# Products of constants between TensorE's work in a graph attention kernel, and a ring of two bank pairs in place of three

## The chip, the core and the metric

The kernel runs on one core of a Trainium2 chip. The metric is the time of one execution on the device in microseconds; lower is better. Engines are named as in the profile: PE is TensorE, DVE VectorE, ACT ScalarE, POOL GpSimd, SP SyncE.

## What is computed

Two graph networks one after the other on 1250 nodes of 512 features and 20000 edges. The first is a GATv2 layer with 8 heads and a four times wider GELU network, the second three rounds of degree-normalised convolution. The part around the change, cut from the reference:

```
xl = (x @ Wl).reshape(-1, HEADS, C);  xr = (x @ Wr).reshape(-1, HEADS, C)
h = leaky_relu(xl[src] + xr[dst], NEG_SLOPE)
e = einsum('ehc,hc->eh', h, att)                       # the score stage
ex = exp(e - segment_max(e, dst)[dst]);  alpha = ex / denom[dst]
out = segment_sum(alpha[..., None] * xl[src], dst)     # the sum stage
x = x + out;  h = gelu(norm(x) @ W1 + b1) @ W2 + b2    # the network
```

## The kernel before

Everything is hand-ordered: one program per engine, and semaphores between them. The stages in order of time:

1. **Projections and sort (0 to 221 us).** Nodes are normalised and projected in 10 blocks of 128. Between the steps of the projections (`projections`, L609, advanced step by step) TensorE does the two passes of a radix sort of the edges by target: `digit_sums` (L655) and `pick` (L643, matmuls of one-hot rows at L650), which follow batches of one-hots that DVE makes at L1312 to L1322.
2. **Score stage (228 to 521 us).** The sorted edges lie in 88 pairs of tiles (NG = 88, a tile is 128 edges). Per pair n: POOL issues two indirect gathers of 128 rows of `left_table` (L568), at most DEPTH = 6 pairs ahead of `sources_kept`; ACT (`seed`, L999) copies the gathered rows into a pair of PSUM banks (L1006), then 16 columns of them to `source_linear` (L1007, which raises `sources_kept`); PE (`add_right`, L694) adds the target rows with four matmuls of a one-hot (L701) and does two small ones into bank 7 (L710); DVE reads the bank pair, applies the relu and the weights (L1493, which frees the pair), and reduces (L1495). The bank pairs form a ring, ZRING = 3: pair n uses banks 2(n mod 3) and 2(n mod 3)+1, and `seed(n)` waits until DVE has read pair n-3. Every two pairs, PE spreads target numbers into bank 6 (`spread_local`, L691, ahead of the even pair's `add_right`) and ACT turns them into the one-hots (`target_hots`, L991 and L996). ACT's order is seed(even), target_hots, seed(odd). Ahead of the stage PE primes the ring's banks with a product of constants, 128x512 of fp16 (L717).
3. **Softmax (521 to 554 us).** Transposes on PE (L729, L739), two tiny products (L732, L734), scans on DVE, exp on ACT.
4. **Sum stage (554 to 827 us).** The 88 pairs again: DVE weights the gathered rows, PE sums them (L755, L756, banks 0 to 3) and counts edges (L766, banks 5 to 7).
5. **Network (827 to 1070 us).** `turn_rows` (L772) transposes the first three blocks, ACT and DVE split them (L913, L1064, L1615), then `hidden_product` (L784, L793) and `output_product` (L796, L807, banks 2 to 5) alternate.
6. **Convolutions (1070 to 1294 us).** L847 and L863 on PE.

Of the kernel before, what the change touches and what calls it, by code (L numbers as in the profile page):

```python
# [14 lines left out]
P = 128  # L15
# [37 lines left out]
def build(nc, ins, out):  # L53
# [25 lines left out]
    DEN = 2 * HEADS + 2  # L79
    SPLITS = 2  # L80
    TW = D + HEADS
    ZRING = 3
    QUAD = 2 * PAIR
    LINEAR_TILES = 512 // (2 * HEADS)
    COUNT_AT = 5 * 512
# [11 lines left out]
    with ExitStack() as ctx:  # L97
        sem = lambda n: ctx.enter_context(nc.semaphore(n))
        count = lambda n: Count(sem(n))
# [7 lines left out]
        bank = ctx.enter_context(nc.psum_tensor("bank", [P, 8, 512], F32))  # L107
# [73 lines left out]
        iota_node = plan.take(NP, dt=FP16)  # L181
# [163 lines left out]
        def advance(program, steps):  # L345
            for _ in range(steps):
                next(program, None)
# [255 lines left out]
        def tensor(t):  # L603
            def turn(rows_ap, psum, done):
                for k in range(KC):
                    ins_ = t.transpose(bank[:, psum, k * P:(k + 1) * P], rows_ap[:, k * P:(k + 1) * P], ident[:, :])
                ins_.then_inc(*done.up())

            def projections():  # L609
                def turn_block(b):  # L610
                    t.wait_ge(twice_normed.sem, b + 1)
                    if b < 2:
                        t.wait_ge(columns_ready.sem, 1)
                    else:
                        t.wait_ge(trans_ready.sem, b - 1)
                    turn(x_in[:, b, :], b % 2, x_turned)
                turn_block(0)
                yield
                for b in range(NB):
                    if b + 1 < NB:  # L620
                        turn_block(b + 1)
                        yield
                    for side, w in enumerate((w_left, w_right)):
                        t.wait_ge(trans_ready.sem, b + 1)
                        t.wait_ge(d_w[side], 16)
                        if b:
                            t.wait_ge(rows_kept.sem, 2 * (b - 1) + side + 1)
                        for k in range(KC):
                            ins_ = t.matmul(bank[:, 2 + side, :], trans[b % 3][:, k, :], w[:, k, :], start=(k == 0), stop=(k == KC - 1))  # L629
                            if k < KC - 1:  # L630
                                yield
                        ins_.then_inc(*projected.up())
                        if side == 0:
                            yield
                    t.wait_ge(att_folded.sem, 2)
                    if b >= 2:
                        t.wait_ge(tile_ready.sem, 2 * (b - 1))
                    for k in range(KC):
                        ins_ = t.matmul(bank[:, 4 + b % 2, 0:2 * HEADS], trans[b % 3][:, k, :], wa[:, k, :, :].rearrange("p i h -> p (i h)"), start=(k == 0), stop=(k == KC - 1))
                    ins_.then_inc(*att_projected.up())  # L640
                    yield

            def pick(nth, out_rows, width):  # L643

                for j in range(EJ - SHARE):
                    n, at = nth * BATCHES + j // BATCH, (j % BATCH // QUARTET, j % QUARTET)
                    if j % BATCH == 0:
                        t.wait_ge(batch_hot.sem, n + 1)
                    for psum, rows in ((6, pick_dst[n % 3]), (7, pick_src[n % 2])):
                        ins_ = t.matmul(bank[0:out_rows, psum, 0:width], rows[R0, at[0], 0:out_rows, at[1]], pick_col[n % 2][R0, at[0], 0:width, at[1]],  # L650
                                        start=(j == 0), stop=(j == EJ - SHARE - 1))
                    if j % BATCH == BATCH - 1:
                        ins_.then_inc(*picked.up())
# [7 lines left out]
            t.wait_ge(constants.sem, 1)  # L661
            t.wait_ge(d_vectors, 16 * len(vector_rows))
            t.transpose(bank[:, 7, 0:VECTORS], columns_in[0:VECTORS, :], ident[0:VECTORS, 0:VECTORS]).then_inc(*vectors_turned.up())
            projecting = projections()
            advance(projecting, COUNT_STEPS)
            digit_sums(LOW)
            advance(projecting, LOW_STEPS)
            pick(0, EP, EJ)
            advance(projecting, HIGH_STEPS)
            digit_sums(HIGH)  # L670
# [13 lines left out]
            def spread_local(m):  # L684
                if m == 0:
                    t.wait_ge(halves_ready.sem, 1)
                else:
                    t.wait_ge(hot_t_ready.sem, m)
                for q in range(QUAD // P):
                    c = QUAD // P * m + q  # L690
                    ins_ = t.matmul(bank[:, 6, q * P:(q + 1) * P], local_half[:, c:c + 1].broadcast_to([P, P]), ident_half, start=True, stop=True)  # L691
                ins_.then_inc(*local_spread.up())

            def add_right(n):  # L694
                at = t.value_load(block_of[0:1, n:n + 1], min_val=0, max_val=NB - 1)
                t.wait_ge(hot_t_ready.sem, n // 2 + 1)
                t.wait_ge(seeded.sem, n + 1)
                for i in range(2):
                    mine = hot_t[n // 2 % 2][:, (n % 2 * 2 + i) * P:(n % 2 * 2 + i + 1) * P]
                    for part in (xr_hi, xr_lo):  # L700
                        ins_ = t.matmul(bank[:, 2 * (n % ZRING) + i, :], mine, part[:, bass.ds(at, 1), :].rearrange("p b n -> p (b n)"),  # L701
                                        start=False, stop=(part is xr_lo), skip_group_check=True)
                ins_.then_inc(*rows_added.up())
                for i in range(2):
                    c = 2 * n + i
                    mine = hot_t[n // 2 % 2][:, (n % 2 * 2 + i) * P:(n % 2 * 2 + i + 1) * P]
                    if c % LINEAR_TILES == 0 and c:
                        t.wait_ge(targets_kept.sem, c // LINEAR_TILES)
                    at_column = c % LINEAR_TILES * 2 * HEADS
                    ins_ = t.matmul(bank[:, 7, at_column:at_column + 2 * HEADS], mine,  # L710
                                    linear[:, bass.ds(at, 1), :, :].rearrange("p b w h -> p (b w h)"), start=True, stop=True, skip_group_check=True)
                ins_.then_inc(*linear_added.up())
            spread_local(0)
            t.wait_ge(keys_copied.sem, 1)
            t.wait_ge(tile_ready.sem, 2 * NB)
            for k in range(2 * ZRING):
                ins_ = t.matmul(bank[:, k, :], iota_node[:, 0:P], iota_node[:, 0:512], start=True, stop=True)  # L717
# [14 lines left out]
            t.matmul(bank[H8, 6, 0:4 * SG], is_head[:, :], ends, start=True, stop=True).then_inc(*ends_summed.up())  # L732
            t.wait_ge(carries_laid.sem, 1)
            t.matmul(bank[:, 6, 128:128 + 2 * SG], to_rows[:, :], carry_rows[H8, :], start=True, stop=True).then_inc(*carries_spread.up())  # L734
            for k0, k1 in PARTS:
                t.wait_ge(shifted_down.sem, SK)
                t.wait_ge(exp_ready.sem, k1)
                for k in range(k0, k1):
                    ins_ = t.transpose(flat[:, k * P:(k + 1) * P], turned[:, k * P:(k + 1) * P], ident[:, :])  # L739
                ins_.then_inc(*exp_turned.up(k1 - k0))  # L740


            for n in range(NG):
                w, psum = weighted[n % 2], 2 * (n % 2)
# [15 lines left out]
                for i in range(2):  # L760
# [3 lines left out]
                    for at in range(0, NP, 512):  # L764
                        end = min(NP, at + 512)
                        ins_ = t.matmul(flat[:, COUNT_AT + at:COUNT_AT + end], low_hot[n // 2 % 2][:, :, c % QUARTET], code_hot[c % 4][:, at:end],  # L766
                                        start=(c == 0), stop=(c == NC - 1), skip_group_check=True)
# [4 lines left out]
            def turn_rows(b):  # L772
                t.wait_ge(normed.sem, b + 1)
                if b < 2:
                    t.wait_ge(sums_added.sem, NG)
                else:
                    t.wait_ge(rows_moved.sem, b - 1)
                turn(rows2[b % 2], 6 + b % 2, rows_turned)
# [5 lines left out]
            def hidden_product(n):  # L784
                s, (g, f) = n % 2, steps[n]
                cols, slot = cols_of(g), g % 2
                t.wait_ge(w1_lo_ready.sem, n + 1)
                t.wait_ge(rows_lo.sem, GROUPS[g][-1] + 1)
                if n >= 2:
                    t.wait_ge(gelu_done.sem, n - 1)  # L790
                terms = [(a, b, k) for a, b in three((w1_hi[s], w1_lo[s]), (turned_hi[slot], turned_lo[slot])) for k in range(KC)]
                for i, (a, b, k) in enumerate(terms):
                    ins_ = t.matmul(bank[:, s, 0:cols], a[:, k, :], b[:, k, 0:cols], start=(i == 0), stop=(i == len(terms) - 1))  # L793
                ins_.then_inc(*hidden_done.up())

            def output_product(n):  # L796
# [10 lines left out]
                        ins_ = t.matmul(bank[0:rows, 2 + q, :], a[:, q * P:q * P + rows], w, start=(f == 0 and i == 0), stop=(f == FC - 1 and i == 2))  # L807
                ins_.then_inc(*output_done.up())

            for b in GROUPS[0]:  # L810
                turn_rows(b)
            hidden_product(0)
            for n in range(LAST_STEP):
                if n in TURN_AT:
# [1074 lines left out]
```

## Time and profile before

| | |
|---|---|
| median of 3 runs | 1290.31 us (1283.88 to 1298.33) |
| the profiled execution | 1296.28 us |
| its span, first to last instruction | 1294.0 us |
| granted PE clock over the span | 0.901 of full speed |
| PE, DVE, ACT, POOL busy | 83%, 80%, 52%, 34% of the span |

The 2.3 us between the profiled execution's time and its span lie outside the instructions. A granted clock of 1.00 is 2.4 GHz, 0.50 is 1.2 GHz; a value between is a mean over a stretch that had both.

### The profile page before, as it was taken

What the parts mean: (1) busy time and instruction counts of PE and PEld (TensorE: products, weight loads), DVE (VectorE), ACT (ScalarE), POOL (GpSimd) and SP (SyncE); (2) the same over time, 40 slices, a digit from 0 to 9 for tenths busy, and PEclk for the clock granted to TensorE, in tenths of its full rate; (3) what the DMA queues carried; (4) which work ended last, traced back from release to release, by engine and by line L of the source; (5) the groups of instructions that cost most, each with busy time, mean ns of one, the idle gap of its engine ahead of it and who ended that gap; (6) DMA issues with size and microseconds to landing.
All of it is one profiled execution on the core that took longest, in us unless ns stands there. A gap on an engine that the chain in (4) does not pass through costs nothing.

```text
span 1294.0 us, 15548 instructions
## 1 busy us (share of the span) xinstructions
PE 1072.8 (83%) x4827; PEld 798.3 (62%) x4847; DVE 1029.2 (80%) x1458; ACT 677.2 (52%) x1257; POOL 443.6 (34%) x412
## 2 busy tenths in 40 slices
PE   3989988465656565189999999699999999999998
PEld 2477455354445454145555545389888888889896
DVE  8999998586768678899999999885776778583934
ACT  4601200465645556268888888767655674342420
POOL 2071072665556564267666777000002100000000
PEclk9989888776777677589999999899999999999999
DMA  5000001655656566256666667400001202001002
GB/s 185 34 10 14 25 10 38 182 162 154 169 151 173 155 171 131 74 157 187 191 193 189 183 191 178 156 2 17 9 1 34 63 2 76 5 1 41 1 1 81
DMA packets 43433, 122.81 MB, mean 95 GB/s; under 512 B 7838, under 2 KB 8626, under 8 KB 43352
## 3 DMA queue, kind: packets, MB, share of 16 engines
q0 software_dynamic: 29184, 93.81, 27.0%
q1 hardware_dynamic: 14168, 27.98, 6.7%
q8 instruction: 44, 0.72, 0.2%
q14 instruction: 37, 0.30, 0.1%
HBM read 116.13 MB, written 5.59 MB: 94 GB/s over the span
## 4 chain that ended last, share of the span: by engine, by line
PE 58%; DVE 15%; ACT 13%; another core or an unknown queue 6%; issue 6%; DMA 1%; SPq 1%; ACTq 1%; DVEq 0%
PE bank L847 10%; PE bank L755 8%; PE bank L807 8%; PE bank L793 8%; PE bank L863 7%; PE bank L766 6%; PE bank L650 5%; ACT bank L1006 3%; PE bank L701 3%; ACT counts L1033 2%; ACT arena L991 2%; ACT hot_t L996 2%; DVE counts L1248 2%; ACT hot L920 1%
## 5 line engine op out<-in xcount | busy, mean ns | idle before, releaser
L568 POOL DMA_INDIRECT arena<-left_table,arena x352 | 364.0, 1034 | 246.8 <-issue 96.7
L701 PE MATMUL bank<-xr_hi,hot_t 128*128 x176 | 102.7, 584 | 121.2 <-ACT bank L1006 83.9
L755 PE MATMUL bank<-arena,hot 128*128 128x512 f32 x352 | 177.4, 620 | 4.0 <-DVE den_parts L1583 4.0
L1493 DVE SCALAR_TENSOR_TENSOR arena<-bank,arena 128x1024 f32<-128x1024 f32 x88 | 107.8, 1225 | 75.2 <-PE bank L701 42.5
L847 PE MATMUL bank<-counts_r,ns 128*128 128x512 f32 (+2 forms) x720 | 137.1, 349 | 0.0
L847 PEld LDWEIGHTS bank<-counts_r,ns 128*128 128x128 f32 x720 | 125.6, 188 | 10.4
L1033 ACT ACTIVATE counts<-bank 128x1280 f32 x88 | 108.9, 1238 | 40.9 <-issue 22.6
L701 PEld LDWEIGHTS bank<-xr_hi,hot_t 128*128 128x128 f32 x176 | 45.9, 261 | 131.3 <-issue 125.2
L991 ACT ACTIVATE arena<-bank,minus_own 128x512 f32<-128x512 f32 x44 | 30.2, 687 | 173.9 <-remote 73.5
L766 PE MATMUL bank<-arena 128*128 128x512 bf16 (+1 forms) x508 | 109.9, 349 | 7.7 <-DVE arena L1591 3.8
L1495 DVE TENSOR_REDUCE arena<-arena 128x16 f32<-128x1024 f32 x88 | 107.4, 1220 | 3.0
L1579 DVE TENSOR_TENSOR arena<-arena 128x1024 f32<-128x1024 f32 x88 | 107.3, 1219 | 0.0
L560 POOL DMA_INDIRECT moved<-counts x32 | 57.7, 1802 | 129.9 <-DVE counts L1297 61.7
L756 PE MATMUL bank<-den_parts,hot 128*128 128x18 f32 x176 | 101.9, 579 | 0.0
L650 PE MATMUL bank<-arena 125*125 125x160 f16 (+1 forms) x576 | 89.8, 332 | 12.8 <-DVE arena L1316 12.7
L650 PEld LDWEIGHTS bank<-arena 125*125 125x125 f16 (+1 forms) x576 | 74.8, 156 | 28.0 <-DVE arena L1316 16.2
L1006 ACT ACTIVATE bank<-arena 128x1024 f32<-128x1024 f32 x88 | 89.6, 1018 | 4.0 <-PE bank L717 2.7
L1591 DVE TENSOR_SCALAR arena<-arena 128x1280 bf16<-128x1280 f16 x176 | 90.1, 555 | 1.0 <-remote 0.6
L701 PE MATMUL bank<-xr_lo,hot_t 128*128 x176 | 90.9, 516 | 0.0
L766 PEld LDWEIGHTS bank<-arena 128*128 128x128 bf16 x528 | 52.6, 117 | 59.5 <-ACT counts L1033 17.7
L592 POOL CAST counts_r<-counts 128x1280 fp32r<-128x1280 f32 x10 | 13.2, 1316 | 202.3 <-issue 170.9
L629 PE MATMUL bank<-arena 128*128 128x512 f32 x160 | 75.7, 625 | 0.8 <-ACT arena L913 0.8
(248 smaller groups left out, 2201.6 us busy)
## 6 DMA issues: line engine op xcount, KB each, us to landing
arena<-left_table,arena POOLq DMA_INDIRECT x352
arena<-in_x_dram SPq DMA_DIRECT2D x18, 256.0 KB, 4.8
arena<-in_L_gnn_W_dram SPq DMA_DIRECT2D x8, 512.0 KB
arena<-in_L_gnn_W_dram SPq DMA_DIRECT2D x2, 1536.0 KB, 10.7
arena<-in_L_gnn_W_dram SPq DMA_DIRECT2D x3, 1024.0 KB, 5.2
left_table<-arena SPq DMA_DIRECT2D x10, 260.0 KB, 2.0
out_dram<-state SPq DMA_DIRECT2D x9, 256.0 KB
arena<-in_L_gnn_Wl_dram SPq DMA_DIRECT2D x1, 1024.0 KB, 9.3
```

The costliest lines, as they stand in the source:

```text
L568: g.indirect_dma_start(out=gathered[n % DEPTH][:, i, :], out_offset=None, in_=left_table, in_offset=bass.IndirectOffsetOnAxis(ap=src_of[:, ...
L650: ins_ = t.matmul(bank[0:out_rows, psum, 0:width], rows[R0, at[0], 0:out_rows, at[1]], pick_col[n % 2][R0, at[0], 0:width, at[1]], start=( ...
L701: ins_ = t.matmul(bank[:, 2 * (n % ZRING) + i, :], mine, part[:, bass.ds(at, 1), :].rearrange("p b n -> p (b n)"), start=False, stop=(part ...
L755: t.matmul(bank[:, psum, :], as_float(hot[c % 4]), w[:, i, :], start=(i == 0), stop=(i == 1))
L766: ins_ = t.matmul(flat[:, COUNT_AT + at:COUNT_AT + end], low_hot[n // 2 % 2][:, :, c % QUARTET], code_hot[c % 4][:, at:end], start=(c == 0 ...
L793: ins_ = t.matmul(bank[:, s, 0:cols], a[:, k, :], b[:, k, 0:cols], start=(i == 0), stop=(i == len(terms) - 1))
L847: ins_ = t.matmul(bank[:, SUM_BANKS[part][k], 0:n], lhs, rhs, start=(s == 0 and half == 0), stop=(s == NB - 1 and half == 1))
L1006: a.activation(bank[:, at:at + 2, :], gathered[n % DEPTH][:, :, 0:D], ACT.Copy).then_inc(*seeded.up())
L1033: a.activation(counts[:, :, bass.ds(at * P, P)], flat[:, COUNT_AT:COUNT_AT + NP].rearrange("p (b n) -> p b n", n=P), ACT.Copy).then_inc(*c ...
L1493: v.scalar_tensor_tensor(y, bank[:, at:at + 2, :], 0.0, over(att_relu, 1, 2), ALU.max, ALU.mult).then_inc(*rows_weighted.up())
L1495: v.tensor_reduce(sc, y.rearrange("p i (h c) -> p (i h) c", c=C), AX.X, ALU.add).then_inc(*pair_scored.up())
L1579: v.tensor_tensor(w.rearrange("p i (h c) -> p i h c", c=C), gathered[s][:, :, 0:D].rearrange("p i (h c) -> p i h c", c=C), over(weights[:, ...
```

## The change

A helper issues products of two constants (`iota_node`, fp16, 128x128 times 128x512) into a bank that nobody reads. It has no semaphore: it waits for nothing and nobody waits for it; it only occupies PE's in-order stream. It is called with

- 3 products (bank 6) ahead of the projections, right behind the transpose of the vectors;
- 6 (bank 7) ahead of the first `pick`;
- 1 (bank 4) at the end of each of the 88 `add_right`;
- 5 (bank 4) behind the carries of the softmax, and 5 ahead of the sum stage;
- 7 ahead of the network's first `turn_rows`, 2 behind each of three, 3 ahead of the first `hidden_product` (bank 4).

That is 123 products. To free bank 4 in the score stage the ring has two bank pairs in place of three; the priming loop at L716 then covers 4 banks, not 6.

```diff
-    ZRING = 3
+    ZRING = 2
+
+    SPARE = 4
@@ tensor
+            def keep_busy(psum, count):
+
+                for _ in range(count):
+                    t.matmul(bank[:, psum, :], iota_node[:, 0:P], iota_node[:, 0:512], start=True, stop=True)
+
@@
             t.transpose(bank[:, 7, 0:VECTORS], columns_in[0:VECTORS, :], ident[0:VECTORS, 0:VECTORS]).then_inc(*vectors_turned.up())
+            keep_busy(6, 3)
             projecting = projections()
             advance(projecting, COUNT_STEPS)
             digit_sums(LOW)
             advance(projecting, LOW_STEPS)
+            keep_busy(7, 6)
             pick(0, EP, EJ)
@@ add_right
                 ins_.then_inc(*linear_added.up())
+                keep_busy(SPARE, 1)
@@
             t.matmul(bank[:, 6, 128:128 + 2 * SG], to_rows[:, :], carry_rows[H8, :], start=True, stop=True).then_inc(*carries_spread.up())
+            keep_busy(SPARE, 5)
             for k0, k1 in PARTS:
@@
                 ins_.then_inc(*exp_turned.up(k1 - k0))
+            keep_busy(SPARE, 5)
@@
+            keep_busy(SPARE, 7)
             for b in GROUPS[0]:
                 turn_rows(b)
+                keep_busy(SPARE, 2)
+            keep_busy(SPARE, 3)
             hidden_product(0)
```

## Rows read from the trace of the kernel before

**Rows 1.** The page: granted PE clock in tenths, in 40 slices of 32.35 us

```profile
PEclk9989888776777677589999999899999999999999
```

**Rows 2.** Busy time by stage: score, sums' head, sums, network's head, first product

```profile
core 0: us, PE busy (x) PEld busy (x) DVE busy (x) ACT busy (x) POOL busy (x), PEclk, DMA share, GB/s
...
228.00:521.00 293.00, 167.52 (x701) 137.88 (x699) 214.81 (x180) 161.06 (x268) 168.63 (x179) 0.71 0.60 161
554.00:560.00 6.00, 5.50 (x11) 2.52 (x13) 4.93 (x8) 0.00 (x0) 5.00 (x4) 0.50 0.39 98
560.00:827.00 267.00, 259.57 (x1027) 137.56 (x1044) 250.67 (x389) 227.07 (x431) 176.21 (x160) 1.00 0.64 178
827.00:842.00 15.00, 3.50 (x14) 2.14 (x12) 13.73 (x29) 11.37 (x23) 0.00 (x0) 0.60 0.83 297
842.00:848.70 6.70, 6.62 (x25) 6.65 (x26) 4.36 (x8) 3.43 (x5) 0.00 (x0) 0.63 0.01 4
```

**Rows 3.** Groups of the score stage (228 to 521): count, busy, mean ns, idle before, releaser

```profile
L568 POOL DMA_INDIRECT arena<-left_table,arena x179 | 171.3, 957 | 124.7 <-ACT counts L1007 66.8 <-issue 57.9
L1493 DVE SCALAR_TENSOR_TENSOR arena<-bank,arena 128x1024 f32<-128x1024 f32 x88 | 107.8, 1225 | 75.2 <-PE bank L701 42.5 <-remote 28.1 <-issue 2.4
L991 ACT ACTIVATE arena<-bank,minus_own 128x512 f32<-128x512 f32 x43 | 29.6, 687 | 114.3 <-remote 73.5 <-PE bank L691 28.6 <-issue 12.3
```

**Rows 4.** Busy time of one cycle of the score stage and of its gather burst

```profile
382.70:403.10 20.40, 11.42 (x48) 9.43 (x48) 14.67 (x12) 11.43 (x20) 11.37 (x12) 0.75 0.56 158
...
387.00:403.00 16.00, 9.91 (x46) 8.19 (x44) 12.22 (x10) 7.75 (x14) 10.32 (x11) 0.81 0.70 199
```

**Rows 5.** Timeline of that cycle: start, duration, instruction, idle before and its releaser

```profile
376.92 0.61 PE L691 MATMUL bank<-arena 128*128 128x128 bf16 x4
...
382.66 0.69 ACT L991 ACTIVATE arena<-bank,minus_own 128x512 f32<-128x512 f32 x1 [6.45 <-remote]
...
387.66 1.23 DVE L1493 SCALAR_TENSOR_TENSOR arena<-bank,arena 128x1024 f32<-128x1024 f32 x1 [2.40 <-PE bank L701]
...
390.18 1.22 DVE L1493 SCALAR_TENSOR_TENSOR arena<-bank,arena 128x1024 f32<-128x1024 f32 x1
...
390.92 1.01 ACT L1006 ACTIVATE bank<-arena 128x1024 f32<-128x1024 f32 x1
```

**Rows 6.** The chain that ended last: that cycle, and a later `hidden_product`

```profile
385.49 2.07 PE bank L701 x4
...
387.78 0.48 PE bank L691 x4
...
391.12 1.19 PE bank L701 x4
...
850.78 2.10 PE bank L793 x12
```

**Rows 7.** Clock in stretches of that cycle: the column behind POOL's

```profile
379.30:382.70 3.40, 0.20 (x3) 0.11 (x1) 2.31 (x2) 0.04 (x1) 1.10 (x2) 1.00 0.74 219
382.70:389.50 6.80, 4.01 (x14) 3.36 (x15) 4.25 (x4) 4.68 (x8) 2.94 (x4) 0.50 0.24 63
```

**Rows 8.** Timeline of PE: products of constants, and waits where products are put

```profile
18.23 1.94 PE L606 MATMUL bank<-ident,arena 128*128 128x128 f32 x8 [4.49 <-ACT columns L983]
...
73.64 8.60 PE L650 MATMUL bank<-arena 125*125 125x160 f16 x57 [5.98 <-DVE arena L1316]
...
225.52 2.74 PE L717 MATMUL bank<-arena 128*128 128x512 f16 x6 [1.29 <-DVE counts L1470]
...
554.22 2.05 PE L755 MATMUL bank<-arena,hot 128*128 128x512 f32 x2 [4.03 <-DVE den_parts L1583]
...
842.08 1.62 PE L793 MATMUL bank<-turned_hi,w_hi 128*128 128x384 f32 x4 [3.08 <-DVE turned_lo L1615]
```

**Rows 9.** Busy time of two stretches of the first `pick`, at either clock

```profile
73.60:78.60 5.00, 4.96 (x34) 4.85 (x35) 4.76 (x5) 0.00 (x0) 4.39 (x3) 0.50 0.05 1
83.40:88.40 5.00, 4.96 (x34) 4.83 (x35) 4.77 (x5) 0.00 (x0) 4.15 (x3) 1.00 0.05 1
```

## What to expect of the change


> **What bounds the kernel now.** I read the page first, then busy time by stage, then the groups, the timeline and the chain of waits of the score stage. Most of the kernel is set by a nearly full PE: in the sum stage it is busy 259.57 of 267 us at clock 1.00, with DVE at 250.67 beside it [rows 2]. The slices show where PE's clock is low: from about 220 to 560 us and around 840 us [rows 1]. The score stage is the long one: 293 us, PE busy 167.52, DVE 214.81, clock 0.71 [rows 2]. Nobody is full there, so a chain of waits sets it.
>
> That stage runs in cycles. Between 382.7 and 403.1 there are 12 gathers, so 6 pairs, in 20.4 us, 3.4 us a pair [rows 4]. In the good part of a cycle DVE sets the pace: its L1493 follow each other at 387.66 and 390.18, 2.52 us apart [rows 5]. At that pace 6 pairs would take 15.1 us, so about 5.3 us a cycle are lost, and over the stage 293 - 88 x 2.5 = 73 us. Where they are lost the timeline shows: PE's spreading matmuls are recorded from 376.92 for 0.61 us, but ACT's L991, which waits for nothing else than them, starts at 382.66, after 6.45 us idle with the releaser "remote" [rows 5]. PE's word arrives about 5 us after its record ends. I call this a hold. ACT waited 73.5 us in this way over the stage [rows 3], nearly the whole loss, which at 5.3 us each makes some 14 holds. In the gather burst of a cycle 12 gathers arrive in 16 us at 199 GB/s [rows 4], and the hold ends as that burst ends; POOL, whose ring of 6 pairs is full by then, waits for ACT (66.8 us in all) [rows 3]. What causes the hold the trace doesn't say. It is not the clock alone: in the second half of the hold, from 379.30 to 382.70, it was 1.00 [rows 7].
>
> After a hold comes a fixed path: L991 at 382.66, two ACT steps, PE's four matmuls from 385.49 in 2.07 us, DVE at 387.66: 5.0 us [rows 5, 6]. PE had been idle, so its clock is 0.50 there [rows 7]; at the full clock the same four take 1.19 us [rows 6].
>
> **The change part by part.** One product costs 2.74 / 6 = 0.46 us at the low clock by the six of L717, or 0.43 from start to start [rows 8]. At the full clock no row has it; bounds are the 0.43 and 0.2 (half), and I take 0.22, since 2.07 against 1.19 shows that matmuls of this width follow the clock [rows 6]. The Trainium skill ("TensorE: Matmul & The Clock Gate", Wait — 56ns, not 53.3ns?) gives 426.7 ns and about 216 ns for 512 columns at the two clocks; the sum would be the same by it.
>
> *88 products in the score stage.* On PE they are 88 x 0.22 to 0.43 = 19 to 38 us, in a stage where PE has 293 - 167.5 = 125 us free. On the path only that lies which stands between one `add_right` and the next `spread_local`, for which ACT waited 28.6 us in all [rows 3]. In the cycle shown that is once behind each hold: the product shifts the spread from 387.78 by 0.43, and the even pair's matmuls as well. DVE's own 2.5 us a pair hides most of it: it started L1493 at 390.18 without any idle [rows 5]. I take 0.25 us a cycle, bounds 0 and 0.43. With 14 cycles that is +3.5 us (0 to 6).
>
> The products do not stand inside the waits: they are issued at once behind the pair's last matmul, and PE then waits for ACT as before. In the hold shown PE was busy 0.20 of 3.4 us [rows 7]; one product ahead of that makes it no fuller. So I expect clock 0.50 in the fixed path again, and no gain. Its size if the clock did hold: 2.07 - 1.19 = 0.88 us a cycle, 12 us.
>
> *Ring of two.* `seed(n)` now waits for DVE's read of pair n-2. The seed at 390.92 came while DVE was reading the pair two before it (390.18 + 1.22 = 391.40) [rows 5], so it would start 0.48 us later, and the one-hots behind it on ACT, and the next odd seed. DVE's backlog hides about half: +0.25 a cycle, +3.5 us (0 to 7). In the hold itself the third pair of banks stood empty, because ACT hung in L991 ahead of the next seed; so the smaller ring costs nothing there.
>
> *Products elsewhere.* Three ahead of the projections cost 1.3 us in a wait of 4.49; six ahead of `pick` 2.6 us in one of 5.98 [rows 8]. They gain nothing: in `pick` 34 matmuls ran in 5 us both at clock 0.50 and at 1.00 [rows 9]. Ahead of the sums, 5 products (2.2 us) fit into the wait of 4.03 [rows 8]; the 5 before them stand in the softmax, which DVE sets. The first 6 us of the sums ran at 0.50 [rows 2], and PE sets that stage; at the full clock they would be up to 3 us shorter. The last product ends some 2 us ahead of the first sum, so I take half: -1.5 us (-3 to +0.5). Ahead of the network PE was busy 3.50 of 15 us [rows 2], so 16 products of 7 us at most stand in waits; the last five, 2.2 us, in the wait of 3.08 [rows 8]. The first two products' 24 matmuls took 6.62 us at clock 0.63 [rows 2]; a later `hidden_product` of 12 took 2.10 [rows 6], so two take 4.2: -2 us (-2.4 to +0.5). If the cover ahead of the first `hidden_product` were gone, 2.2 us would be added.
>
> **The sum**, against the profiled execution: 1296.3 + 3.5 + 3.5 - 1.5 - 2 = 1299.8. The median shown lies 6.0 below that execution, so 1293.8; I say 1293 us. Its own range is 1280 to 1303, which is about what a measurement can tell from no change: 1% is 13 us.
>
> **Rivals.**
> *A, faster: the products keep the clock.* PE's share of a cycle rises from 11.42 of 20.4 to about 14 [rows 4], and the fixed path might start at the full clock: -12 us; the product then costs 0.22 and is hidden; the head of sums and network give 4 to 5. 1290 - 16 = 1274. For it: the clock already rises in the middle of each cycle. Against: PE's idle time behind the hold is longer than one product. The Trainium skill (same page, What's actually happening) says that the default state is throttled and activity releases the throttle; the low clock behind PE's idle stretch agrees [rows 7].
> *B, much faster: the holds go.* In the sum stage the same gathers run beside a full PE with clock 1.00, and nothing is held [rows 2]. If holds belong to a PE that comes and goes, more work could end them. Then the gathers' pace sets the stage: 12 in 16 us are 2.67 us a pair [rows 4], 88 x 2.67 = 235, 58 us less: 1232. Against: more busy time was 0.20 of 3.4 us within a hold, and the product doesn't lie there.
> *C, slower: the loop through PE and ACT overtakes DVE.* At the low clock one-hots, odd seed, matmuls and spread took 387.78 + 0.48 - 382.66 = 5.60 us for two pairs [rows 5, 6], already more than DVE's 5.0. The product makes it 6.03, and with two bank pairs nothing is seeded ahead to bridge it (0.48). If the 0.43 shows in all 44 loops, +19; with the ring's 0.48 in them too, +40. It decides from +13, when 30 loops show theirs. I put it at +25 with -3 elsewhere: 1312.
> *D, the products run where PE waits anyway and the ring is never full:* 1290 - 3.5, which is inside the forecast.
>
> **Chances.** Forecast with D 0.43, A 0.24, B 0.06, C 0.27. Of A 0.06 and of C 0.04 would stay within 1%, and the forecast's own spread puts 0.05 outside on either side. Faster by over 1%: 0.24 - 0.06 + 0.06 + 0.05 = 0.29; slower: 0.27 - 0.04 + 0.05 = 0.28; within 1%: 0.43. The range reaches to A and C with their bounds: from 1265 (A with the sums' and network's full gains) to 1318; B (0.06) and the far end of C stay out.
>
> **What would show it.** Right: still some 14 cycles of about 20.4 us in the score stage, L991 waiting some 70 us for "remote", the four L701 behind a hold in about 2.07 us, clock in the stage within 0.05 of 0.71; the stage 293 to 305 us; first sums and first `hidden_product` shorter by 1 to 3 us. Wrong: 1.19 us behind the holds and clock over 0.85 (A); no idle "remote" at L991 and POOL issuing without pause (B); DVE waiting for L701 in the middle of cycles, 2.8 us a pair or more (C). The forecast hangs most on the holds, whose cause I don't know: a product in PE's stream or a later seed might lengthen or shorten each of 14, and 1 us in each is already 1%.

## The result: 0.6% faster, against a forecast of 0.2% slower

The changed kernel takes 1282.84 us (median of 28 runs, 1273.87 to 1289.33), the kernel before 1291.01 us (28 runs, 1282.27 to 1298.33). The ratio is 0.9938, interval 0.9921 to 0.9956. That is 8 us faster, where I had said 1293 us and no change that can be told. The number lies in my range of 1265 to 1318; the direction is wrong and, small as the step is, it is clear of the noise.

The profiled execution of the changed kernel has a span of 1275.8 us, 18.2 less than the 1294.0 of before. That is more than the medians differ, because single executions scatter by up to 9 us either way; three profiles of the kernel before have spans of 1294.0, 1294.0 and 1286.0 us, four of the changed one 1275.8, 1278.6, 1282.9 and 1276.6.

Busy time by stage in the changed kernel, columns as in [rows 2]: score, sums' head, sums, network's head, first two hidden products, the rest.

```profile
228.00:509.00 281.00, 175.34 (x789) 129.40 (x786) 218.13 (x182) 165.02 (x268) 171.57 (x181) 0.82 0.63 171
539.90:546.00 6.10, 5.83 (x18) 2.78 (x18) 5.59 (x10) 1.73 (x3) 4.88 (x5) 0.72 0.60 199
546.00:809.00 263.00, 257.75 (x1021) 136.49 (x1039) 249.44 (x385) 225.30 (x429) 183.08 (x160) 1.00 0.64 178
809.00:824.00 15.00, 8.90 (x30) 4.08 (x28) 13.72 (x29) 11.38 (x23) 0.00 (x0) 0.67 0.84 297
824.00:830.20 6.20, 6.06 (x25) 6.02 (x26) 4.11 (x7) 3.35 (x6) 0.00 (x0) 0.71 0.02 4
830.20:1275.80 445.60, 439.02 (x2141) 380.49 (x2139) 299.40 (x531) 206.37 (x381) 13.16 (x10) 1.00 0.07 24
```

Read against [rows 2]: the score stage ends near 509 in place of 523 (the row there is cut at 521), so most of the difference lies in it, and its clock is 0.82 in place of 0.71. Another 3 us lie in the sum stage, 268.7 us here and 271.8 before from PE's first to its last matmul of it. The last 445 us are the same to 0.3 us. From the start of DVE's first L1493 (L1508 here) to its last reduction the score stage lasts 277.1 us here and 277.7, 282.0 and 276.4 in the other three profiles of the changed kernel, against 292.5, 292.8 and 286.1 before: 278.3 against 290.5 in the mean.

The groups of the score stage answer to [rows 3] (L1508 is the old L1493, L1021 the old L1006, L614 the product):

```profile
L570 POOL DMA_INDIRECT arena<-left_table,arena x181 | 173.2, 957 | 109.7 <-issue 60.0 <-ACT counts L1022 49.8
L1508 DVE SCALAR_TENSOR_TENSOR arena<-bank,arena 128x1024 f32<-128x1024 f32 x88 | 107.8, 1225 | 59.7 <-remote 33.6 <-PE bank L710 21.6 <-DVE arena L1510 1.3
L1021 ACT ACTIVATE bank<-arena 128x1024 f32<-128x1024 f32 x88 | 90.4, 1027 | 34.0 <-DVE arena L1508 25.1 <-issue 4.8 <-PE bank L727 1.8
L614 PE MATMUL bank<-arena 128*128 128x512 f16 x88 | 38.9, 443 | 0.0
```

DVE's idle time ahead of its reads fell from 75.2 to 59.7 us, which is the whole gain of the stage. ACT's seeds, which before never waited for DVE, now do for 25.1 us: the ring of two at work. All their idle time went from 4.0 to 34.0 us. That matters for the next reading: ACT's idle time ahead of its one-hots fell from 114.3 us [rows 3] to 72.6, but ahead of one-hots and seeds together only from 118.3 to 106.6. One cycle on the timeline answers to [rows 5] and [rows 6]:

```profile
369.54 0.69 ACT L1006 ACTIVATE arena<-bank,minus_own 128x512 f32<-128x512 f32 x1 [4.61 <-remote]
...
374.54 1.23 DVE L1508 SCALAR_TENSOR_TENSOR arena<-bank,arena 128x1024 f32<-128x1024 f32 x1 [1.69 <-PE bank L710]
...
377.40 1.23 DVE L1508 SCALAR_TENSOR_TENSOR arena<-bank,arena 128x1024 f32<-128x1024 f32 x1 [0.38 <-DVE arena L1510]
...
379.92 1.23 DVE L1508 SCALAR_TENSOR_TENSOR arena<-bank,arena 128x1024 f32<-128x1024 f32 x1
```

The chain of waits has the fixed path behind the hold:

```profile
369.54 0.69 ACT arena L1006
...
372.37 2.08 PE bank L710 x4
```

The fixed path is as forecast: 5.00 us from ACT's start to DVE's, with PE's four matmuls at 2.08 us, that is at the low clock. The second read comes 2.86 us behind the first, not 2.52. I put these 0.34 us down to the product, which stands between the two pairs on PE (I had 0.25). But then DVE's reads go on at 379.92, 382.43 and 384.94, five in a row at DVE's pace or near it, and only the sixth, at 390.17, is late, by 2.7 us. Before, four went well (387.66 to 395.20), and the fifth and sixth were late, at 399.41 and 403.13, by 1.7 and 1.2 us. In this cycle the hold reaches one pair fewer, and ACT's idle time in it is 4.61 us, not 6.45. The cycle as a whole is 19.8 us long (370.38 to 390.17) in place of 20.4.

Other cycles differ more. In the changed kernel there are some in which ACT gets its one-hots before the hold ends, so that no fixed path follows and only one read is late:

```profile
403.00:406.50 3.50, 3.23 (x18) 2.30 (x18) 3.40 (x4) 1.17 (x2) 2.58 (x4) 1.00 0.73 206
```

```profile
406.97 0.69 ACT L1006 ACTIVATE arena<-bank,minus_own 128x512 f32<-128x512 f32 x1 [2.19 <-remote]
...
409.94 1.22 DVE L1508 SCALAR_TENSOR_TENSOR arena<-bank,arena 128x1024 f32<-128x1024 f32 x1 [2.65 <-remote]
...
412.45 1.22 DVE L1508 SCALAR_TENSOR_TENSOR arena<-bank,arena 128x1024 f32<-128x1024 f32 x1
```

PE did both pairs ahead of this hold at the full clock. ACT sits idle for more than 2.5 us ahead of its one-hots 13 times in the stage of the kernel before and 6 times in the changed one (12 and 11 times in the other two profiles of before, 6 or 7 in the other three of the changed kernel). Behind each of these long waits the four matmuls take 1.7 to 2.07 us in every one of these profiles, nearly always 2.07.

### The profile page after: what moved, and what is told of

It is laid out like the page before. It is cut to its first block, busy times and chain, and to the rows that moved or that the text cites. A ratio compares the mean times of both kernels' runs of the same rounds, so it can differ in the third digit from the quotient of the medians.

```text
span 1275.8 us, 15790 instructions
## 1 busy us (share of the span) xinstructions
PE 1090.4 (85%) x4948; PEld 792.0 (62%) x4968; DVE 1030.0 (81%) x1458; ACT 680.9 (53%) x1257; POOL 451.2 (35%) x412
## 4 chain that ended last, share of the span: by engine, by line
PE 60%; DVE 24%; ACT 7%; issue 4%; another core or an unknown queue 3%; DMA 1%; SPq 1%; ACTq 0%; DVEq 0%
PE bank L862 11%; PE bank L767 10%; PE bank L819 8%; PE bank L805 8%; PE bank L878 7%; PE bank L778 6%; PE bank L657 5%; DVE arena L1508 5%; DVE arena L1510 4%; PE bank L710 3%; ACT bank L1021 2%; DVE counts L1263 2%; ACT counts L1048 1%; DVE arena L1293 1%
## 5 line engine op out<-in xcount | busy, mean ns | idle before, releaser
L570 POOL DMA_INDIRECT arena<-left_table,arena x352 | 371.5, 1055 | 219.2 <-issue 107.0
L710 PE MATMUL bank<-xr_hi,hot_t 128*128 x176 | 92.5, 526 | 101.6 <-ACT bank L1021 75.1
L1508 DVE SCALAR_TENSOR_TENSOR arena<-bank,arena 128x1024 f32<-128x1024 f32 x88 | 107.8, 1225 | 59.7 <-remote 33.6
L710 PEld LDWEIGHTS bank<-xr_hi,hot_t 128*128 128x128 f32 x176 | 40.7, 231 | 123.4 <-issue 117.7
L1021 ACT ACTIVATE bank<-arena 128x1024 f32<-128x1024 f32 x88 | 90.4, 1027 | 34.0 <-DVE arena L1508 25.1
L1006 ACT ACTIVATE arena<-bank,minus_own 128x512 f32<-128x512 f32 x44 | 30.2, 687 | 133.6 <-issue 69.3
L778 PEld LDWEIGHTS bank<-arena 128*128 128x128 bf16 x528 | 52.6, 117 | 57.7 <-ACT counts L1048 18.1
L710 PE MATMUL bank<-xr_lo,hot_t 128*128 x176 | 82.1, 466 | 0.0
```

Of the source, the lines that this page charges most:

```text
L570: g.indirect_dma_start(out=gathered[n % DEPTH][:, i, :], out_offset=None, in_=left_table, in_offset=bass.IndirectOffsetOnAxis(ap=src_of[:, ...
L1021: a.activation(bank[:, at:at + 2, :], gathered[n % DEPTH][:, :, 0:D], ACT.Copy).then_inc(*seeded.up())
L1508: v.scalar_tensor_tensor(y, bank[:, at:at + 2, :], 0.0, over(att_relu, 1, 2), ALU.max, ALU.mult).then_inc(*rows_weighted.up())
```

## Experiments

Medians are each set beside runs of the kernel before on the same chip. Not all chips were alike: on some the kernel before took about 1290 us (A-chips below), on others 1276 to 1278 us (B-chips). The sum stage, which the edits of the score stage leave alone, lasted 268.7 to 273.0 us on A-chips and 264.5 to 265.6 on B-chips, from PE's first to its last matmul of it. A gain was seen on A-chips only.

**Which part carries the gain.** Three parts of the change, on a B-chip first. The ring alone:

```diff
-    ZRING = 3
+    ZRING = 2
```

> The kernel before with the ring of two bank pairs and nothing else. Theory 1 (as predicted: the smaller ring costs a little, the gain comes from the products): 2 to 7 us slower than before, holds of about 6 us every 6 pairs as before, clock in the score stage near 0.71. Theory 2 (the later seeds of the smaller ring shorten the holds themselves): 5 to 10 us faster than before, with the clock still near 0.71.

Measured: 1.0003 (0.9984 to 1.0023), 1277.47 us against 1277.74. The score part, that is the change without its 35 products elsewhere:

```diff
-            keep_busy(6, 3)
-            keep_busy(7, 6)
-            keep_busy(SPARE, 5)
-            keep_busy(SPARE, 5)
-            keep_busy(SPARE, 7)
-                keep_busy(SPARE, 2)
-            keep_busy(SPARE, 3)
```

> The ring of two and the 88 products in the score stage, no products elsewhere. If the gain of the whole change (0.6%, about 8 us) lies in the score stage: 5 to 10 us faster than before, the score stage some 15 us shorter in the profile. If it lies in the heads of the sums and the network: no faster than before, or up to 5 us slower.

Measured: 1.0014 (0.9996 to 1.0033). And the 35 products elsewhere with a ring of three:

```diff
-    ZRING = 2
+    ZRING = 3
...
                 ins_.then_inc(*linear_added.up())
-                keep_busy(SPARE, 1)
```

> Ring of three as before and only the 35 products outside the score stage. My terms for them: 3.5 us faster than before (0 to 5), from about 1.5 us at the head of the sum stage and 2 us in the first hidden products; the first pick unchanged.

Measured: 0.9989 (0.9971 to 1.0007), a gain of 1.4 us in the medians' ratio, compatible with my 3.5 and with nothing. So on this chip no part did anything that can be told. Their profiles make this more than a blank. The run with the products elsewhere leaves the score stage as it was before, so it serves as the kernel before on this chip. ACT's waits for the one-hots there, then in the score part:

```profile
L1005 ACT ACTIVATE arena<-bank,minus_own 128x512 f32<-128x512 f32 x42 | 28.9, 688 | 104.1 <-remote 64.0 <-PE bank L700 35.8 <-issue 4.3
```

```profile
L999 ACT ACTIVATE arena<-bank,minus_own 128x512 f32<-128x512 f32 x42 | 28.9, 687 | 64.8 <-remote 41.6 <-PE bank L698 12.1 <-issue 11.2
```

```profile
231.00:508.00 277.00, 168.61 (x692) 139.42 (x691) 210.67 (x173) 158.21 (x263) 164.54 (x175) 0.71 0.62 168
```

```profile
231.00:508.00 277.00, 173.01 (x765) 126.49 (x765) 207.32 (x171) 160.29 (x259) 162.81 (x174) 0.79 0.61 167
```

The clock rose from 0.71 to 0.79 and "remote" fell from 64.0 to 41.6 us, as on the chip of the result. But the stage took 280.8 us without the products and 285.0 with them; ACT's seeds sat idle for 1.4 us in the first and 45.8 in the second. With the ring alone "remote" is 38.6 us, at a clock of 0.72, in a stage of 278.9 us. So neither the higher clock nor the lower "remote" is in itself a gain.

The whole change again, on an A-chip:

> The whole change once more, beside its own runs of the kernel before. The three parts measured alone gave ratios of 1.0003, 1.0014 and 0.9989. Theory P (the parts add up and nothing else happens): a ratio within 0.997 to 1.003 wherever it runs. Theory Q (what the change is worth depends on the chip and on how long the kernel before takes there): near 0.994 where the kernel before takes about 1290 us, near 1.000 where it takes about 1278 us.

Measured: 0.9951 (0.993 to 0.9973), 1284.08 against 1289.82 us. A profile of the kernel before on that chip has a score stage of 292.8 us and 74.3 us of "remote" ahead of the one-hots, like the first. Then ring, score part and whole change together on another A-chip:

> The smaller ring alone once more, beside the whole change on one chip. Theory R (the ring carries what gain there is, because later seeds shorten the holds): its ratio is that of the whole change within 0.002. Theory P (the products carry it): ratio 1.000 or more while the whole change is faster.

> Ring of two and the 88 products of the score stage, without the others, beside the whole change on one chip. If the score stage carries the gain: its ratio is that of the whole change within 0.002. If the 35 products elsewhere carry it: 1.000 or more, and the whole change lower by 0.002 to 0.003.

> The whole change, as the measure for the two above. If the kernel before takes about 1290 us here: near 0.995 as in the last run of it. If it takes about 1278 us: near 1.000 by the sum of the parts measured there.

Measured: the ring alone 1.0002 (0.998 to 1.0025), the score part 0.9948 (0.9924 to 0.9973), the whole change 0.9947 (0.9925 to 0.997). This settles the part on this chip: the ring alone does nothing, and the 88 products in the score stage, with the ring of two that makes room for them, carry the gain. The products with a ring of three were not tried. A last run was meant to tell the chips apart and met an A-chip again:

> The whole change once more. Where the kernel before took about 1290 us it was 0.9938 to 0.9951. The parts on a chip where the kernel before took 1278 us gave nothing. If the kernel before takes under 1280 us here and the gain belongs to the slower chips: ratio 0.998 to 1.004. If it belongs to the change everywhere and the parts' measurements missed it: 0.993 to 0.996. If the kernel before takes about 1290 us again: 0.993 to 0.996 by either.

> The kernel before, profiled on this chip. If the chip is one of those where it takes under 1280 us: sum stage near 265.5 us in place of 271.5, and the score stage tells where the rest of the 13 us lies: about 285 us with holds of about 60 us in all, or 292 as before. If it takes about 1290 us: 292 and 271.5.

Measured: 0.9927 (0.9904 to 0.9951); the profile of the kernel before there has a score stage of 286.1 and a sum stage of 270.4 us. The whole change was never timed on a B-chip, and the kernel before as it stands never profiled there.

ACT's waits for the spread (the line before, L991), on one A-chip: the ring alone, then the score part, then the whole change; the kernel before had 73.5 us of "remote" on another A-chip [rows 3].

```profile
L991 ACT ACTIVATE arena<-bank,minus_own 128x512 f32<-128x512 f32 x43 | 29.6, 688 | 84.9 <-remote 56.5 <-PE bank L691 27.0 <-issue 0.9
```

```profile
L999 ACT ACTIVATE arena<-bank,minus_own 128x512 f32<-128x512 f32 x43 | 29.6, 689 | 76.4 <-remote 48.8 <-issue 14.1 <-PE bank L698 13.3
```

```profile
L1006 ACT ACTIVATE arena<-bank,minus_own 128x512 f32<-128x512 f32 x43 | 29.5, 687 | 69.6 <-remote 46.4 <-issue 14.4 <-PE bank L700 8.8
```

The ring alone also lowers this wait, but mostly moves it: its seeds at L1006 were idle for 30.9 us, against 4.0 before, and its clock stayed at 0.70. The score part and the whole change move it as well: their seeds were idle for 34.9 and 40.1 us. Ahead of one-hots and seeds together ACT was idle for 118.3 us before, 115.8 with the ring alone, 111.3 with the score part and 109.7 with the whole change. Beyond the ring alone that is 4.5 and 6.1 us less waiting. With the products the clock is 0.77 over the same stretch. The wait for the spread as such falls from 28.6 us [rows 3] to about 9 to 13 in these two, but was 25.4 in the first profile of the changed kernel.

**What the holds hang on.** PE's register load per pair, taken out:

```diff
             def add_right(n):
-                at = t.value_load(block_of[0:1, n:n + 1], min_val=0, max_val=NB - 1)
...
+            at = t.value_load(block_of[0:1, 0:1], min_val=0, max_val=NB - 1)
             for n in range(NG):
```

> The kernel before, but PE loads the block number once ahead of the score stage instead of once per pair, so every pair adds the target rows of the first block (the scores are not the reference's); the work per pair is otherwise the same. If the holds come from PE's register loads, they are gone: no idle time 'remote' ahead of L991 and a score stage near 235 us. If they come with the gathers' traffic or with how PE reports its ends, the stage stays near 290 us with some 14 holds.

Measured, in one run on the first B-chip: stage 279.9 us, 65.2 us of "remote" ahead of L991, against 280.8 and 64.0 in the run that leaves the stage alone. Not the load. Half as many gathers (from the 7th pair on; the waits of ACT and DVE on them are changed to match, and the sum stage still has all):

```diff
-            def gather(n):
-                for i in range(2):
+            def gather(n, both=2):
+                for i in range(both):
...
                     g.wait_ge(sources_kept.sem, n - DEPTH + 1)
-                gather(n)
+                gather(n, 2 if n < DEPTH else 1)
```

> The kernel before, but from the 7th pair on the score stage gathers only the first tile of each pair (the second tile keeps stale rows; not the reference's scores); the sum stage gathers as before. If the holds come with the gathers' traffic: no holds of more than 1 us behind the first, score stage near 225 us, set by DVE at 2.5 us a pair. If they lie in PE alone (clock, load of the block number, spread matmuls): some 14 holds of about 5 us remain.

Measured: 1229.11 us in one run, 61 us less than the kernel before. The stage took 226.2 us, nearly DVE's own 2.5 us a pair, and one hold was left, the first. It gives wrong scores, so this is a probe and not a faster kernel. ACT's wait and the stage, in the kernel with half as many gathers:

```profile
L991 ACT ACTIVATE arena<-bank,minus_own 128x512 f32<-128x512 f32 x42 | 28.8, 686 | 30.1 <-PE bank L691 22.6 <-remote 6.0 <-issue 1.5
```

```profile
231.00:458.00 227.00, 156.28 (x694) 127.58 (x692) 215.16 (x177) 160.31 (x264) 91.58 (x98) 0.79 0.41 114
```

PE's clock is 0.79 with no product at all; PE is busy for 156.28 of 227 us there and for 167.52 of 293 before [rows 2]. The edit changed the pace as well as the number: POOL, which waits for ACT, issues a gather about every 2.5 us (380.31, 382.72 and 385.45 in its timeline) in place of bursts at 1.25. Next, as many gathers, but with rows of 260 words in place of 520, from the 7th pair on:

```diff
-                    g.indirect_dma_start(out=gathered[n % DEPTH][:, i, :], out_offset=None, in_=left_table,
+                    g.indirect_dma_start(out=gathered[n % DEPTH][:, i, 0:words], out_offset=None, in_=left_table if words == TW else left_table.rearrange("n (a w) -> (n a) w", a=2),
...
-                gather(n)
+                gather(n, TW if n < DEPTH else TW // 2)
```

> The kernel before with as many gathers in the score stage, each of 128 rows, but rows of 260 words in place of 520 (from the 7th pair on; not the reference's scores). If the holds come with the bytes moved: gone, stage near 226 us as with half as many gathers. If they come with the number of gathers or of their rows: holds stay, stage above 270 us.

Measured: stage 278.7 us, one run of 1277.23 beside 1275.86 us. Its groups and its stage:

```profile
L991 ACT ACTIVATE arena<-bank,minus_own 128x512 f32<-128x512 f32 x42 | 28.9, 687 | 102.4 <-remote 63.3 <-issue 20.1 <-PE bank L691 19.0
```

```profile
231.00:508.00 277.00, 169.62 (x694) 139.74 (x693) 212.61 (x174) 158.59 (x264) 165.77 (x177) 0.69 0.37 90
```

At 90 GB/s in place of 161 [rows 2], the holds are all there. This is the second B-chip; the first had 64.0 us of "remote" with full rows. They come with the number of gathers, of their rows or with their pace, not with the bytes. A shorter gather ring (the memory for six pairs stays):

```diff
-    DEPTH = 6
+    DEPTH = 4
```

> The kernel before with the gather ring used 4 pairs deep in place of 6. If a hold lasts until the gather burst ends because the ring is full: holds every 4 pairs in place of 6 and each shorter, by the two pairs (5 us) that are not gathered during it. If PE has a period of its own: holds still every 20 us.

Measured: 14 holds, 69.6 us of "remote", and in the middle of the stage still 6 pairs apart (pairs 24, 30, 36, 42, 48), stage 288.9 us. A ring that is full after 4 pairs would have given a hold every 4, so my picture that the full ring ends the burst and with it the hold was wrong. And a slower pace of issue, in the score stage alone:

```diff
+                    for _ in range(2 * paced):
+                        g.wait_ge(*go.now())
+                        g.memset(pace[:, :], 0.0).then_inc(*go.up())
...
                     g.indirect_dma_start(out=gathered[n % DEPTH][:, i, :], out_offset=None, in_=left_table,
...
-                gather(n)
+                gather(n, True)
```

> The kernel before, with two small fills on POOL ahead of each gather of the score stage, each waiting for the one before, which should stretch the gap between gathers from 1.25 us to about 1.5 (the pace of the sum stage, where nothing is held). If the holds come from gathers issued faster than they are taken away: holds gone or rare, a score stage of 265 to 275 us, and the kernel 10 to 20 us faster. If they come from the gathers' bytes at any pace: holds stay at every 6 pairs and the stage is 290 to 320 us, the kernel no faster.

Measured: 0.9993 (0.9966 to 1.002). The timeline of POOL in that kernel:

```profile
391.80 0.33 POOL L571 MEMSET pace<- 128x32 f32 x2
392.27 0.95 POOL L573 DMA_INDIRECT arena<-left_table,arena  x1
393.22 0.33 POOL L571 MEMSET pace<- 128x32 f32 x2
393.69 0.95 POOL L573 DMA_INDIRECT arena<-left_table,arena  x1
```

Gathers now start 1.42 us apart, not 1.25. The holds remain (65.6 us of "remote"), mostly 8 pairs apart in place of 6. The sum stage's pace, about 1.5 (267 us for 176 gathers), was not quite reached, so a slower pace than 1.42 is not ruled out.

**How much work, and where.** Three variants of the score part, all on the second B-chip. Three products per pair:

```diff
-                keep_busy(SPARE, 1)
+                keep_busy(SPARE, 3)
```

> The score part (ring of two) with 3 products per pair in place of 1, 264 in all. Theory K (the products gain through the clock: with one the stage went from 0.70 to 0.78 and lost 9 us): clock above 0.9 and another 5 to 10 us faster, unless PE becomes the bound; PE work per pair is then about 2.3 us at the full clock, still under DVE's 2.5. Theory L (the products delay the spread, and any more of them cost): slower than with one by 5 us or more.

Measured: 1.007 (1.0046 to 1.0095), slower, at a clock of 0.89 in the stage. The profiled execution was the fastest of its 12 (1273.4 against a median of 1285.62), so its waits are on the low side:

```profile
L999 ACT ACTIVATE arena<-bank,minus_own 128x512 f32<-128x512 f32 x42 | 28.9, 689 | 78.4 <-PE bank L698 52.6 <-remote 22.3 <-issue 3.5
```

"Remote" shrinks to 22.3 us, and the wait for the spread itself grows to 52.6, as it would if the products stood in the way of the spread. Products of 16 columns:

```diff
-    t.matmul(bank[:, psum, :], iota_node[:, 0:P], iota_node[:, 0:512], start=True, stop=True)
+    t.matmul(bank[:, psum, 0:16], iota_node[:, 0:P], iota_node[:, 0:16], start=True, stop=True)
```

> The score part (ring of two) with the 88 products cut from 512 to 16 columns, so that they are one more matmul with almost no work. Theory K: no gain (ratio 0.998 or more) and the clock of the stage back at 0.70 to 0.72. If the instruction as such does it (an end behind the last matmul of a pair that lets its completion go): the gain of the 512 columns (ratio near 0.995) at the low clock, and shorter holds.

Measured: 1.0049 (1.0027 to 1.007), clock 0.70, 59.7 us of "remote". One more instruction as such gains nothing here. The product behind the spread:

```diff
                 ins_.then_inc(*linear_added.up())
-                keep_busy(SPARE, 1)
...
                     spread_local(n // 2 + 1)
+                keep_busy(SPARE, 1)
                 add_right(n)
```

> The score part with each product moved from the end of add_right to behind spread_local, so that ACT's one-hots never wait for it. Theory K with my term for the path (0.25 us a cycle of 14): the same gain as the score part and up to 3.5 us more where the score part gains. If the product's place doesn't matter: equal to the score part within 0.002.

Measured: 1.0075 (1.0052 to 1.0098), score stage 290.1 us in its profile, with a hold every 6 pairs. The clock was 0.80. Nothing was gained by taking the product off the path to the spread. The three may be compared with one another: the clock goes from 0.70 to 0.80 to 0.89, and none is faster than the kernel before. The score part itself was timed on the other B-chip (1.0014, at most 1.0033), so that comparison goes across chips. And since even the score part gains nothing on a B-chip, none of the three can say how it gains on an A-chip.

## Why the prediction was wrong, step by step

- *Reading of before.* Right: the score stage runs in cycles of holds, DVE sets the pace between them, and the holds are where the time goes. The kernel with half as many gathers, with one hold left, took 226.2 us for the stage, near my 220. But the 73 us lost are not 14 times 5.3: one wait of DVE, near the start of the stage, was 13.5 us long (the last number below is the longest single wait), and without it 59 us are left, some 11 holds of that size:

```profile
DVE arena L1493 <- PE bank L701: 42.5, 18, 13.5
```

- *"The products do not stand inside the waits ... So I expect clock 0.50 in the fixed path again, and no gain."* The first half holds where ACT waits through a hold: the four matmuls behind it take 2.07 or 2.08 us as before. The step that failed is the second half, the gain put at nothing. I priced the clock only in the fixed path and took the hold and what follows it as a constant, 5.3 us a cycle whatever PE does. On the chip of the result it is not: "remote" ahead of ACT's one-hots went from 73.5 us to 38.9 in the first profile of the changed kernel and 46.4 in another, mostly moved to the seeds, but DVE's idle time ahead of its reads, which sets the stage, fell from 75.2 to 59.7 us. Some holds reach one pair fewer, and some are no longer followed by the fixed path. My term for the score stage was +7 us; it is -12 us in the mean of the profiles, about -7 by the score part's ratio of 0.9948. Why the products do this stays open: on a B-chip they raised the clock and lowered "remote" about as much, and the stage was not shorter.
- *Product, +3.5 us.* The second read behind a hold comes 0.34 us later, against my 0.25, in the cycle shown. That the product's place matters, I only argued, and the variant behind the spread speaks against it.
- *Ring of two, +3.5 us.* Mis-sized: 1.0002 and 1.0003, both intervals ending at 1.0025 or below, so at most 3.2 us and likely nothing. ACT waits 25.1 us for DVE in its seeds, in time that it had spent in the holds.
- *The products elsewhere, -3.5 us.* Mis-sized. At the sums' head the clock is 0.72 in the first 6 us, not 0.50 [rows 2], and from the first L755 to the second pair's counts it takes 6.6 us against 7.8 before: -1.2, near my -1.5. At the network's head 24 matmuls take 6.02 us against 6.62 [rows 2], only -0.6 of my -2: the products ended at 823.2, 0.94 us ahead of the first of these, and the clock still came to full only within them. The first pick's 32 matmuls take 4.89 us either way. Together the 35 products measured 0.9989. The head of the network in the changed kernel, on PE's timeline:

```profile
819.94 1.12 PE L608 MATMUL bank<-ident,arena 128*128 128x128 f32 x4 [0.68 <-DVE arena L1246]
820.85 2.34 PE L614 MATMUL bank<-arena 128*128 128x512 f16 x5
824.14 1.62 PE L805 MATMUL bank<-turned_hi,w_hi 128*128 128x384 f32 x4 [0.94 <-DVE turned_lo L1630]
...
827.90 0.86 PE L805 MATMUL bank<-turned_hi,w_hi 128*128 128x384 f32 x4
```

  Four matmuls take 1.62 us at first and 0.86 in the fourth group, and the five products ran at the low clock themselves, 2.34 us for five.
- *The rivals.* B named the right direction with the wrong size: it said that holds belong to a PE that comes and goes and that more work could end them. DVE's idle time fell by a fifth; the holds were not ended. I gave it 0.06 because I had no middle case of a hold that shrinks. I had set it aside with "more busy time was 0.20 of 3.4 us within a hold", which counts the second half of the wait alone. In the 3.4 us before, where the hold begins, PE was busy all the time, at the low clock:

```profile
375.90:379.30 3.40, 3.40 (x15) 2.82 (x13) 1.59 (x3) 0.30 (x2) 2.69 (x3) 0.50 0.74 217
```

  A is wrong in its place (the fixed path, where there is one, stayed at the low clock), and that its total, 1274, is nearer than mine is luck as far as these runs show. C failed for one product. For three the wait for the spread, 52.6 us, points to it, but that profile is of the fastest execution and does not show the loop setting the pace.
- *The sign of being wrong* was named at the end of the prediction, "1 us in each is already 1%"; 7 to 12 us over some 14 cycles are 0.5 to 0.9 us in each.

What stays open: why PE's completions come late at all; how a product of 512 columns shortens what a hold costs on an A-chip (the clock rises with it, but on B-chips the clock rose to 0.79, 0.80 and 0.89 without a gain); and why the gain shows only on the chips with the slower kernel before. A version that computes the same and beats the changed kernel was not found.

## What to carry to other kernels

When a wait has a cause that the trace doesn't name, don't carry it through the sum as a constant: give the case in which it shrinks or grows by a fifth its own price and chance. Don't take a higher clock, or a smaller wait of one kind, for a gain: look at the idle time of the engine that sets the stage, here DVE, and at where the wait may have gone, here to the seeds. Work on constants in an engine's stream can gain or lose: one product per pair gained 0.5% on A-chips and nothing on a B-chip, three lost 0.7% on another B-chip. And time a change of under 1% on more than one chip before believing its size.

## What the runs showed of the hardware

- In this stage ACT starts some 5 us after the recorded end of the only matmuls it waits for, while gathers stream in. The trace shows the late start and doesn't name what causes it. With half as many gathers, one every 2.5 us or so, it is gone but for once (6.0 us in all). With rows half as long it is not (63.3 us), and neither a shorter ring (69.6 us), fewer register loads (65.2 us) nor a gap of 1.42 us in place of 1.25 (65.6 us) removes it. Each of these is one profile. The stage with its gathers halved makes the kernel 61 us faster, more than anything else tried here.
- The granted clock of the stage and its length do not go together: 0.79 with 285.0 us and 0.71 with 280.8 us on one chip, 0.80 with 290.1 us and 0.70 with 288.2 us on another.
- The kernel before took 1290 to 1292 us on three chips and 1276 to 1278 us on two others, with the sum stage at about 271 and 265 us.
